# A recurrent attention stage: one exponential and two products on GpSimd in place of two biased exponentials on ScalarE

**Profile.** How to read it: one execution, slowest core, us unless ns; L and a number is a source line. 1 busy time by engine, 2 the same in 40 slices (tenths; PEclk the granted TensorE clock), 3 DMA queues, 4 the chain that set the end, 5 groups by cost and what they waited for, 6 DMA issues and landing times. The chain is left out here.

```text
span 1209.4 us, 26183 instructions
## 1 busy us (share of the span) xinstructions
PE 1148.8 (95%) x8284; PEld 803.6 (66%) x8284; DVE 694.7 (57%) x1385; ACT 558.3 (46%) x1138; POOL 571.5 (47%) x690
## 2 busy tenths in 40 slices
PE   1489999999999999999999899999999999999998
PEld 1376777777777777777777776666666666666653
DVE  6788787777777877877878855322232222222112
ACT  6777554554554545546546453333333333333220
POOL 5777455345355454454355632344444444444320
PEclk9999999999999999999999999999999999999999
DMA  8555443343343333433354325989989998988749
GB/s 242 133 152 122 113 89 81 78 92 82 75 92 78 90 84 73 102 79 79 106 97 75 59 50 118 204 174 173 166 172 177 166 182 167 179 158 137 123 57 318
DMA packets 296007, 150.99 MB, mean 125 GB/s; under 512 B 236125, under 2 KB 260725, under 8 KB 295776
## 3 DMA queue, kind: packets, MB, share of 16 engines
q1 hardware_dynamic: 277024, 112.24, 41.5%
q0 software_dynamic: 18048, 37.47, 17.6%
q10 hardware_dynamic: 832, 0.02, 0.0%
HBM read 77.17 MB, written 52.31 MB: 107 GB/s over the span
## 5 line engine op out<-in xcount | busy, mean ns | idle before, releaser
L1068 PE MATMUL PU<-xT,wreg 128*128 128x256 f16 x4224 | 502.5, 275 | 2.7 <-DVE srng L1361 2.7
L1068 PEld LDWEIGHTS PU<-xT,wreg 128*128 128x128 f16 x4224 | 414.1, 99 | 82.0 <-issue 1.8
L1176 PE MATMUL PU<-acc,wkv 128*128 x1284 | 214.5, 312 | 0.0
L791 POOL DMA_INDIRECT moe_d<-wkv,acc x71 | 112.0, 1578 | 214.9 <-ACT wkv L971 214.9
L1101 PE MATMUL PD<-wreg,hreg 128*128 128x512 f16 x858 | 206.4, 379 | 0.0
L1176 PEld LDWEIGHTS PU<-acc,wkv 128*128 128x128 f16 x1284 | 125.2, 97 | 69.4
L1598 DVE TENSOR_TENSOR wkv<-PR,wkv 128x384 f16<-128x384 f32 x71 | 39.6, 557 | 208.1 <-ACT wkv L965 208.1
L674 POOL TENSOR_TENSOR hreg<-srng,hreg 128x256 f16<-128x256 f32 x165 | 122.3, 744 | 64.9 <-ACT hreg L893 64.0
L1197 PE MATMUL PD<-acc,wkv 128*128 (+1 forms) x639 | 149.7, 379 | 1.5 <-DVE wkv L1598 1.5
L877 ACT ACTIVATE srng<-PU 128x256 f32<-128x256 f32 x176 | 66.9, 380 | 181.4 <-PE PU L1068 141.7
L1101 PEld LDWEIGHTS PD<-wreg,hreg 128*128 128x128 f16 x858 | 83.9, 98 | 73.5
(11 more groups left out here) (176 smaller groups left out, 1324.7 us busy)
## 6 DMA issues: line engine op xcount, KB each, us to landing
wreg<-in_L_ffn_w_up_gate SPq DMA_DIRECT2D x48, 176.0 KB, 3.8
acc<-in_x SPq DMA_DIRECT2D x32, 256.0 KB, 3.4
xhl_d<-wkv SPq DMA_DIRECT2D x32, 256.0 KB, 2.4
wkv<-in_ctx SPq DMA_DIRECT2D x112, 64.0 KB, 2.5
k_d<-wkv SPq DMA_DIRECT2D x28, 256.0 KB, 3.4
wkv<-k_d SPq DMA_DIRECT2D x112, 64.0 KB
moe_d<-acc SPq DMA_DIRECT2D x13, 512.0 KB, 3.5
out<-moe_d SPq DMA_DIRECT2D x2, 3328.0 KB, 21.3
```

Source lines behind the costliest of these rows:

```text
L791: pool.indirect_dma_start(out=moe_d, out_offset=bass.IndirectOffsetOnAxis(ap=didx[:, t:t + 1], axis=0), in_=ostage[t % 3], in_offset=None, ...
L1068: mm = pe.matmul(PU[r][:, gu * UN:(gu + 1) * UN], sU[:, m, gu, a, kt, :], xT[:, u.par, b, kt, :], start=(kt == 0 and a + b == 0), stop=(kt ...
L1176: mm = pe.matmul(up_set[t % 2][gu][:, 0:I], xgT[:, t % 4, a, kt, :], weights(h, ((gu * 2 + b) * KT + kt) * I, P, I), start=(kt == 0 and a ...
```

**Timings so far.**

| engine | busy us | share of the span |
|---|---|---|
| PE (TensorE) | 1148.8 | 95% |
| DVE (VectorE) | 694.7 | 57% |
| ACT (ScalarE) | 558.3 | 46% |
| POOL (GpSimd) | 571.5 | 47% |

**Task.**

```python
def _wkv(time_decay, time_first, k, v):
    w = -jnp.exp(time_decay)
    u = time_first
    ...
    def step(carry, kv_t):
        aa, bb, pp = carry                 # running sums, held relative to exp(pp)
        kt, vt = kv_t
        ww = u + kt
        q = jnp.maximum(pp, ww)
        e1 = jnp.exp(pp - q)
        e2 = jnp.exp(ww - q)
        y_t = (e1 * aa + e2 * vt) / (e1 * bb + e2)
        ww2 = pp + w
        q2 = jnp.maximum(ww2, kt)
        e1b = jnp.exp(ww2 - q2)
        e2b = jnp.exp(kt - q2)
        return (e1b * aa + e2b * vt, e1b * bb + e2b, q2), y_t
    ...
x = x + jnp.tanh(g_xattn[0]) * wkv(layernorm(x), ctx_2048)
x = x + jnp.tanh(g_ffn[0]) * ffn(layernorm(x))     # top-2 of 8 experts plus a shared gated MLP
```

**Patch.** Before, ScalarE reads the turned keys in PSUM and makes `E1` in four activations of 128 columns (bias `e12[:, 1]`) and `E0` in four more (bias `e12[:, 0]`), since the bias differs for each block of 128 channels. `E1` has two buffers that alternate with the tile.

After, ScalarE makes `exp(k)` once, in one activation of 512 columns, into a buffer `ek`. GpSimd multiplies it by `exp(e12[:, 0])` into `scan_in` and by `exp(e12[:, 1])` into `nd[:, 1]`, a buffer that no longer alternates. So the second product of a tile waits for the division of the tile before (`y_done`), the first for its scan (`scanned`), and the next exponential for both products (`k2_ready`). The new stage `factors` stands 16 (tile 0) and 10 (tile 1) steps ahead of the unit; the exponential of tile 1 moves from 12 to 14 steps ahead in `STAGE_AT`. VectorE's `den` now waits for `k2_ready`. The factors themselves are exponentiated once at the start.

```diff
@@ FIRST_AT
     "exp_k": (-18, -12),
+    "factors": (-16, -10),
     "turn_v": (-16, -10),
@@ STAGE_AT
-    "exp_k": (-18, -12),
+    "exp_k": (-18, -14),
     "turn_v": (-17, -11),
     "load_v": (-16, -10),
+    "factors": (-16, -10),
@@ buffers
-        den2 = carve(D).rearrange("p (k t) -> p k t", k=KT)
+        ek = carve(D)
-        numb = nd[:, 0]
-        denb = [nd[:, 1], den2]
@@ GpSimd
+            def factors(c):
+                first = isinstance(c, int) and c == 0
+                if first:
+                    pool.wait_ge(exps, 3)
+                ekv = ek.rearrange("p (k t) -> p k t", k=KT)
+                pool.wait_ge(ek_ready, c + 1)
+                if not first:
+                    pool.wait_ge(scanned, c)
+                pool.tensor_tensor(scan_in[:, 1, :, 1:SEG], ekv, e12[:, 0, :].unsqueeze(2).to_broadcast([P, KT, P]),
+                                   ALU.mult)
+                if not first:
+                    pool.wait_ge(y_done, c)
+                pool.tensor_tensor(nd[:, 1], ekv, e12[:, 1, :].unsqueeze(2).to_broadcast([P, KT, P]),
+                                   ALU.mult).then_inc(k2_ready, 1)
@@ GpSimd, one step of a unit
+                    for v, k in tiles_at("factors", u, s):
+                        factors(v.tile(k))
                     for v, k in tiles_at("den", u, s):
-                        add_den(v.tile(k), k)
+                        add_den(v.tile(k))
@@ ScalarE
+            act.activation(e12[:, :, :], e12[:, :, :], ACT.Exp).then_inc(exps, 1)
...
-            def exp_k(c, k):
+            def exp_k(c):
                 act.wait_ge(k_turned, c + 1)
-                if not (isinstance(c, int) and c < 2):
-                    act.wait_ge(y_done, c - 1)
-                for kt in range(KT):
-                    act.activation(denb[k][:, kt], PT[:, kt * P:(kt + 1) * P], ACT.Exp, bias=e12[:, 1, kt:kt + 1])
                 if not (isinstance(c, int) and c == 0):
-                    act.wait_ge(scanned, c)
-                for kt in range(KT):
-                    ins = act.activation(scan_in[:, 1, kt, 1:SEG], PT[:, kt * P:(kt + 1) * P], ACT.Exp, bias=e12[:, 0, kt:kt + 1])
-                ins.then_inc(ek_ready, 1)
+                    act.wait_ge(k2_ready, c)
+                act.activation(ek, PT[:, :], ACT.Exp).then_inc(ek_ready, 1)
@@ VectorE, den
-                dve.wait_ge(ek_ready, c + 1)
+                dve.wait_ge(k2_ready, c + 1)
                 if k == 0:
                     dve.memset(scan_in[:, :, :, 0], 0.0).then_inc(carried, 1)
-                    dve.memset(denb[k][:, :, 0], 1.0).then_inc(nd_ready, 1)
+                    dve.memset(nd[:, 1, :, 0], 1.0).then_inc(nd_ready, 1)
...
-                dve.tensor_tensor(numb, v, denb[k], ALU.mult).then_inc(d_used, 1)
+                dve.tensor_tensor(nd[:, 0], v, nd[:, 1], ALU.mult).then_inc(d_used, 1)
```

More of the change, by code:

```diff
@@ L350, in build @@
         k_norm = sem("k_norm"); k_turned = sem("k_turned"); v_turned = sem("v_turned"); v_used = sem("v_used")
-        ek_ready = sem("ek_ready");
+        ek_ready = sem("ek_ready"); k2_ready = sem("k2_ready")
         d_used = sem("d_used"); scanned_d = sem("scanned_d"); summed_d = sem("summed_d"); nd_ready = sem("nd_ready")
@@ L640, in inv_std, with add_den @@
                                    ALU.mult).then_inc(inv_done[n], 1)
-            def add_den(c, k):
+            def factors(c):
[12 more added lines that the diff above has]
+                                   ALU.mult).then_inc(k2_ready, 1)
+            def add_den(c):
                 pool.wait_ge(d_used, c + 1)
                 pool.wait_ge(scanned_d, c + 1)
-                pool.tensor_tensor(denb[k], denb[k], scan_out[:, 1, :, 0:P], ALU.add).then_inc(summed_d, 1)
+                pool.tensor_tensor(nd[:, 1], nd[:, 1], scan_out[:, 1, :, 0:P], ALU.add).then_inc(summed_d, 1)
             def add_num(c):
                 pool.wait_ge(scanned, c + 1)
-                pool.tensor_tensor(numb, numb, scan_out[:, 0, :, 0:P], ALU.add).then_inc(summed, 1)
+                pool.tensor_tensor(nd[:, 0], nd[:, 0], scan_out[:, 0, :, 0:P], ALU.add).then_inc(summed, 1)
             def send_slots(r, t):
@@ L904, in unit @@
                     for v, k in tiles_at("exp_k", u, s):
-                        exp_k(v.tile(k), k)
+                        exp_k(v.tile(k))
                         if v.fixed and v.v == 0 and k == 0:
@@ L1007, in turn_v @@
                 else:
-                    pe.wait_ge(exps, 1)
-                    pe.wait_ge(consts, 2)
+                    pe.wait_ge(exps, 3)
                 pe.wait_ge(v_in[k], 16 * (u.v + 1))
@@ L1258, in gate_table @@
             def gate_table():
-                dve.wait_ge(exps, 3)
+                dve.wait_ge(exps, 4)
                 dve.tensor_scalar(gates[:, 0:1], gates[:, 3:4], 1.0 / (WS * HS), None, ALU.mult).then_inc(tabs, 1)
@@ L1322, in num, with divide @@
                                        scan_in[:, 0].rearrange("p k s -> p (k s)"), 0.0, ALU.mult, ALU.add).then_inc(scanned, 1)
-            def divide(c, k):
+            def divide(c):
                 wait_alone(summed_d, c + 1)
-                dve.reciprocal(denb[k], denb[k]).then_inc(rcp_done, 1)
+                dve.reciprocal(nd[:, 1], nd[:, 1]).then_inc(rcp_done, 1)
                 dve.wait_ge(rcp_done, c + 1)
                 dve.wait_ge(summed, c + 1)
-                dve.tensor_tensor(numb, numb, denb[k], ALU.mult).then_inc(y_done, 1)
+                dve.tensor_tensor(nd[:, 0], nd[:, 0], nd[:, 1], ALU.mult).then_inc(y_done, 1)
             def add_y(c):
@@ L1507, in unit @@
                     for v, k in tiles_at("divide", u, s):
-                        divide(v.tile(k), k)
+                        divide(v.tile(k))
                     for v, k in tiles_at("den", u, s):
```

**Forecast.** It took TensorE to bind the loop, latency the start and VectorE's own work the end of phase one. 1211.2 plus 1.8 (+1.1 first tile, +0.2 norms, about 0.5 slower VectorE) gave 1213.0 us, range 1209.5 to 1217.5.

**After the run.** The edit cost 0.54% of the run time.

With the change the kernel took 1218.04 us (median, 1217.88 to 1219.26) against 1211.18 (1210.78 to 1213.42) for the kernel before, beside it on the same chip: ratio 1.0054, with a 95% interval of 1.0043 to 1.0066. It is slower by about 6.9 us. The profiled execution took 1217.21 us, with a span of 1215.5 us, which is 6.1 us more than before.

The account below looks back on a forecast made before the run.

Parts of the forecast that it names:

- The mechanism at the first tile: Start: one exponential and two products replace the exponentials on the chain TensorE waits for, so it slips by about 1.1 us.
- Held norms: After the second tile, whose products hide: later products may cost 0.2 us by holding GpSimd in front of a norm.
- Nothing of this reaches TensorE in the loop: Loop over the units: ScalarE and GpSimd keep idle time and products stand steps ahead of their reader, so no cost.
- The products fall into GpSimd's gaps: End of phase one: VectorE's own work binds and the products use GpSimd's idle time, with no cost added.
- The 0.5 us set aside for a slower VectorE: Whole kernel: about 0.5 us for VectorE slowed by a busier GpSimd.
- The strongest opposite case: First MLP unit and end of phase one: in-order GpSimd holds back remainders, weight splits and VectorE's chain, some 5 us: 1216.5.

**Why the prediction was wrong.**

The prediction was no clear change, 1213.0 us, with a first tile later by 1.1 us, norms held by 0.2 us, VectorE slowed by 0.5 us, nothing in the loop and nothing at the end. The kernel with the change took 1218.04 us against 1211.18 (ratio 1.0054, 1.0043 to 1.0066): clearly slower, by 6.9 us where 1.8 were forecast, and 0.5 us beyond the upper end of the range, 1217.5.

**The main cause is the time of the two products on GpSimd**, 1.04 us each and 67 us in all, on an engine that works in order and whose small operations and sums others wait for. With ScalarE's eight activations kept as they were, and only two GpSimd operations of the same size and at the same place added for each tile, the kernel took 1226.4 us against 1210.11 (ratio 1.0131, 1.0114 to 1.0147): the load alone costs 16.3 us. The change costs about 9 us less than that. The likely reason is ScalarE's relief, one activation of 0.60 us for eight of about 2.3 us together, but this is argued and not shown: the other differences between the two kernels (one buffer instead of two, the exponential of tile 1 two steps earlier, operations that follow each other without a gap) are in the 9 us too.

Step by step:

- *The mechanism at the first tile was right, its size too large.* One exponential and two products take the place of eight activations on a chain that TensorE waits for. The prediction took 0.81 us and 1.2 us from neighbouring rows and came to 1.1 us; the passes took 0.60 and 1.04 us, and VectorE went on 0.64 us later (12.43 instead of 11.79 us), TensorE's router matmul of that tile 0.73 us later.
- *Held norms: 0.2 us predicted, 1.0 to 1.8 us measured.* This is the first step that failed. TensorE's slip, which is how much later than before its router matmul of a tile starts, grew from 1.12 us at tile 1 to 2.92 at tile 2, and was 2.79 us at 138 us. A second trace, of the change with one weight split at 683 us moved and all the same up to 670 us, has 2.16 us at 138 us; the granted clock was higher there (0.88 from 77 to 91 us, against 0.82 from 77 to 92). The prediction asked whether GpSimd had idle time on average. From 53 to 66 us it had almost none, busy 12.23 us of 13 with the change and 9.74 before it. A norm whose statistics were ready at 60.4 us got its scale at 62.05 before and at 65.89 after, and VectorE, which works in order, came 3.21 us later to the split behind that norm and so later to the next tile's division. With the added operations for tiles 0 to 3 alone the kernel before took 1214.01 us (ratio 1.0029, 1.0019 to 1.0038).
- *"Nothing of this reaches TensorE in the loop" failed, by 1.1 us.* TensorE is busy 99.96 us of 100 there (200 to 300 us), and yet its turn of `y` starts 0.2 us later at one place in every two units. GpSimd's share of 56% said nothing of this. At five places GpSimd runs both products and a norm ahead of the hidden layer's remainder, which then lies beside VectorE's scan: these five scans took 1.54 us instead of 1.22, and the division and the turn behind them came late. The traces locate this, and no run isolates it. The cure by order does not work, since with the products behind the norms the kernel took 1248.35 us (ratio 1.0323, 1.0297 to 1.0348), as VectorE then waited for the products (16.4 us in 12 waits).
- *"The products fall into GpSimd's gaps" at the end failed, by 2 us.* They did find a gap on GpSimd. But VectorE ran a weight split at that time, and it took 2.73 us instead of 0.76, on the stretch that the prediction itself called bound by VectorE. The 0.5 us set aside for a slower VectorE was for all of the kernel. With the operations added for the last tile alone, the split took 1.75 us and the kernel 1213.07 us (ratio 1.0019, 1.0009 to 1.0029). With the change kept and the split moved by one step, it took 0.69 us and TensorE's slip at the last tile fell from 6.03 to 3.80 us, 2.0 of the 2.2 us at the end of phase one; in the times (1216.7 us, ratio 1.0051, 1.0038 to 1.0065) this cannot be told from the change, whose ratio is 1.0054.
- *The strongest opposite case had the mechanism*: GpSimd, in order and with more to do, holding back others at the start and VectorE's chain at the end, for 1216.5 us. Of the places that it named, the end of phase one is borne out; at the start it was a second norm more than the remainders. It did not name the loop, where the late remainder cost 1.1 us.

A prediction that priced the three places by rows of before would have needed GpSimd's timeline at 53 to 66 us and VectorE's at 678 us, both to be had from the trace of the kernel before.

What stays open: what the start would give back. The kernel with tiles 0 to 3 on ScalarE had the first marks on time (0.6 us late at tile 2 instead of 2.9) but a wait of its own, and gave nothing at the end. Nor was any kernel run that keeps the late remainder off VectorE's scan in the loop.

**What to carry to other kernels.**

When work moves from one engine to a less busy one, do not ask for the receiver's share but for its timeline at the moments where the slowest engine waits: in a full stretch of an in-order engine every added microsecond arrives at whoever waits for something behind it. An operation that moves to GpSimd also cost VectorE time here where VectorE ran an instruction with two inputs in SBUF beside it, and so did an old GpSimd operation that the new ones had made late; look for such neighbours at each place where VectorE binds. To tell a load from its order, put a dummy of the same length into the old kernel: here one experiment showed that the added work alone costs the old kernel 16 us, where the whole change costs 7.

**What the runs showed of the hardware.**

**GpSimd and VectorE excluded each other, one instruction at a time.** The split of 128 x 512 takes 0.69 us alone. Beside GpSimd operations on tensors it ended at 679.19 us before, where the GpSimd operation beside it ended at 678.64; with the change at 685.66, where the last of three such operations with no gap between them ended at 685.10; with operations added for the last tile alone at 680.09, where the first ended at 679.53. Each time that is 0.55 or 0.56 us after the end. In the last case there was a gap of 0.07 us between the two operations, the split went in, and the second GpSimd operation was stretched from 1.04 to 1.38 us. The other way around, a GpSimd operation on one column took 0.98 us instead of 0.26 while VectorE's scan, 64.59 to 65.81 us, was running; it ended at 65.89. A scan of VectorE that began at 287.45 us, beside a GpSimd operation that ended at 287.91, took 1.54 us instead of 1.22.

What decides which engine goes next is open. At 683 us the split waited through three GpSimd operations without a gap. In the kernel before, VectorE's scan from 67.54 us ended at 69.98 and so went in between two GpSimd operations that also stand without a gap (66.32 to 68.90, 68.86 to 70.45), and the second was stretched from 0.67 to 1.59 us.

Not every VectorE instruction is held: the reciprocal of 128 x 512, with one input in SBUF, took 3.319 to 3.353 us in all 32 cases, and the product of a tile in PSUM with one in SBUF 0.671 to 0.692 us, while the product of two tiles in SBUF ranged from 0.691 to 2.414 us.

The Trainium skill ("SBUF — State Buffer", section "SBUF: two separate sides") calls the pair of ports that the two engines share an exclusive lock and no division of bandwidth, taken for a whole instruction, also by a VectorE instruction with two inputs in SBUF where the GpSimd operation reads SBUF. By that rule, the trace agrees, both in the split (2.73 us instead of 0.69) and in the instructions that are not held (3.319 to 3.353 us). It also says that whichever starts first gets the pair; here a split recorded at 682.93 us, ahead of the product at 683.08, still waited for it, behind a GpSimd operation already running from 682.45.

**The granted clock fell with TensorE's waits.** The windows of 60 to 80 us (the last three columns are the granted clock, the DMA share and GB/s), after:

```profile
60.00:80.00 20.00, 15.23 (x120) 12.09 (x119) 15.69 (x30) 10.46 (x20) 18.20 (x17) 0.80 0.68 178
```

and before:

```profile
60.00:80.00 20.00, 16.79 (x143) 14.01 (x142) 17.95 (x33) 13.45 (x29) 15.22 (x14) 0.91 0.73 189
```

A mean of 0.80 means that TensorE ran part of the window at the lower level, 1.2 GHz. After the wait of 3.73 us at 73.57 us the nine matmuls behind took 2.08 us, where they took 1.14 us at the upper level, 2.4 GHz, behind a wait of 0.31 us. Part of this was covered, since the next wait of TensorE shrank from 2.90 to 0.84 us. The rest was not. From that turn of `y` to the mark at 92.08 us TensorE had no wait, and the slip grew from 1.82 to 2.90 us at a granted clock of 0.82 (77 to 92 us; 0.88 from 75 to 89 us before). In the kernel with the split moved, whose program is the same up to 670 us, it was 0.88 from 77 to 91 us, and the slip 2.15 us at the same mark.

The time of an execution went with it too. Of the five with the split moved, two took 1214.7 and 1215.0 us at a mean granted clock of 0.996 and 0.997, and three 1216.7 to 1216.9 us at 0.990 to 0.992. This spread is as large as the gain of the moved split in the trace, which is of an execution at 0.997, against 0.992 for the change.
